# A routed mixture of experts: the turning of the token tiles regrouped from two halves per iteration to one set of four, one iteration ahead

### What does this kernel compute?

```python
def layer0_ffn(x, gate_w, gate_b, w1, b1, w2, b2, ln_g, ln_b):          # E = 8 experts, D = 128, F = 512
    logits = (x @ gate_w + gate_b) / TEMP
    keep = one_hot(top_k(logits, 2).indices, E).any(-2)
    gate_probs = softmax(where(keep, logits, -inf))
    h = gelu(einsum('bsd,edf->bsef', x, w1) + b1)
    out = einsum('bse,bsed->bsd', gate_probs, einsum('bsef,efd->bsed', h, w2) + b2)
    return layernorm(out) * ln_g + ln_b

def layer1_ffn(x, wg, w1, w3, w2):                                       # E = 8, H = 128, inner width 256
    topk_w, topk_idx = top_k(softmax(x @ wg.T), 2)
    expert_w = sum(one_hot(topk_idx, E) * (topk_w / sum(topk_w))[..., None], axis=1)
    y = einsum('tei,ehi->teh', silu(einsum('th,eih->tei', x, w1)) * einsum('th,eih->tei', x, w3), w2)
    return einsum('te,teh->th', expert_w, y)

x = L0_attn_x                                                            # (4, 1024, 128) float32
x = x + 0.5 * layer0_ffn(layernorm(x), ...)
x = x + state_space(layernorm(x), ...)
x = x + 0.5 * layer0_ffn(layernorm(x), ...)
x = x + 0.5 * layer1_ffn(layernorm(x), ...)
x = x + rwkv(layernorm(x), ...)
x = x + 0.5 * layer1_ffn(layernorm(x), ...)
return x
```

### What does the change do?

The four tiles of an iteration are turned in one go after the first tile of the iteration before, and ScalarE copies them in one instruction of 512 columns; before, there were two goes and two copies of 256 columns. `xsT` becomes two buffers of four tiles (before: two of two). SyncE issues the tile load of two iterations on ahead of the iteration's four weight loads; before, behind them. In the one iteration before each part, where the load must wait for the part's tokens, it stays behind the weight loads. The condition that a tile load waits on (`turned`) moves with the turning, and the start values of `h_ready` are now eight in both kinds of layer.

```diff
--- before.py
+++ after.py
@@ -405,7 +405,7 @@
 
         xs = L.sb("xs", [P, 2 * BODY, D])
         pause = L.sb("pause", [P, SUB])
-        xsT = [L.sb(f"xsT{k}", [P, SET, P]) for k in range(2)]
+        xsT = [L.sb(f"xsT{k}", [P, BODY, P]) for k in range(2)]
         weights = L.sb("weights", [P, BODY, WIDE if any_gelu else FF])
         hid = L.sb("hid", [P, RING, FF if any_gelu else FI])
         sil = L.sb("sil", [P, BANKS, FI]) if any_swiglu else None
@@ -492,7 +492,7 @@
         @block.sync
         def _(sp):
             table_of = {"gelu": res.get("w1"), "swiglu": res["s13"]}
-            used_of = {"gelu": hid_ready, "swiglu": h_ready}
+            used_of = {"gelu": (hid_ready, BANKS), "swiglu": (h_ready, 2 * BODY)}
 
             def load(i, stage):
                 at = i - ITER0[stage]
@@ -509,19 +509,25 @@
             def body(i, stages, needs=None, loads=True):
 
                 now, fills, loading = stages
+                used, given = used_of[kinds[now]]
+
+                def load_tiles():
+                    sp.wait_ge(turned, i + 1)
+                    sp.wait_ge(loaded, i * 16 + 32)
+                    sp.sem_inc(held, 1)
+                    load(i + 2, loading)
+
+                if loads and not needs:
+                    load_tiles()
                 experts = experts_of(i + 1)
                 for j in range(BODY):
-                    sp.wait_ge(used_of[kinds[now]], i * BODY + (j + 1 + BANKS))
+                    sp.wait_ge(used, i * BODY + (j + 1 + given))
                     sp.sem_inc(held, 1)
                     fill(j, experts[j], kinds[fills])
                 if needs:
                     sp.wait_ge(sent[needs], SENT[needs])
                     sp.wait_ge(table_ready, needs + 1)
-                if loads:
-                    sp.wait_ge(turned, i * 2 + 2)
-                    sp.wait_ge(loaded, i * 16 + 32)
-                    sp.sem_inc(held, 1)
-                    load(i + 2, loading)
+                    load_tiles()
 
             if start:
                 start(sp)
@@ -594,21 +600,21 @@
                 pe.matmul(counts[p][:, w:2 * w], res["before"][:, :], chosen, start=True, stop=True)
                 pe.matmul(counts[p][:, 2 * w:3 * w], res["ones"][:, :], chosen, start=True, stop=True).then_inc(counted, 1)
 
-            def turn_set(k, half, i, odd):
+            def turn_tiles(i, odd):
 
                 pe.wait_ge(loaded, i * 16 + 16)
-                pe.wait_ge(set_ready, k + 1)
-                for j in range(SET):
-                    last = pe.transpose(turn[:, j * P:(j + 1) * P], xs[:, odd * BODY + half * SET + j, :], ident[:, :])
+                pe.wait_ge(set_ready, i + 1)
+                for j in range(BODY):
+                    last = pe.transpose(turn[:, j * P:(j + 1) * P], xs[:, odd * BODY + j, :], ident[:, :])
                 last.then_inc(turned, 1)
 
-            def first_products(s, j, i):
-                if j % SET == 0:
-                    pe.wait_ge(set_ready, i * 2 + (j // SET + 2))
+            def first_products(s, j, i, odd):
+                if j == 0:
+                    pe.wait_ge(set_ready, i + 2)
                 pe.wait_ge(weights_ready[j], i * 16 + 16)
                 pe.wait_ge(hid_ready, s + 1)
                 for c in range(FF // P):
-                    last = pe.matmul(hb[j][:, c * P:(c + 1) * P], weights[:, j, c * P:(c + 1) * P], xsT[j // SET][:, j % SET, :],
+                    last = pe.matmul(hb[j][:, c * P:(c + 1) * P], weights[:, j, c * P:(c + 1) * P], xsT[odd][:, j, :],
                                      start=True, stop=True)
                 last.then_inc(h_ready, 1)
 
@@ -631,13 +637,11 @@
                 expert_of = lambda d: pe.snap((word >> (3 * (u * BODY + d))) & (E - 1), min_val=0, max_val=E - 1)
                 for j in range(BODY):
                     s = i * BODY + j
-                    if j == 0:
-                        turn_set(i * 2 + 1, 1, i, odd)
-                    first_products(s, j, i)
+                    first_products(s, j, i, odd)
                     if not (first and j < LAG):
                         second_products(s - LAG, (j - LAG) % BODY, expert_of(j), now if j >= LAG else was)
-                    if j == 2 and not last:
-                        turn_set(i * 2 + 2, 0, i + 1, 1 - odd)
+                    if j == 0 and not last:
+                        turn_tiles(i + 1, 1 - odd)
                     for part in beside.get(j, []):
                         part()
                 if first:
@@ -648,7 +652,7 @@
 
 
             pe.sem_inc(xt_used, XT)
-            pe.sem_inc(h_ready, 2 * SET)
+            pe.sem_inc(h_ready, 2 * BODY)
             pe.sem_inc(out_ready, RING)
             for p in range(EARLY):
                 for q in range(QUADS[p]):
@@ -660,7 +664,7 @@
             pe.wait_ge(table_ready, 1)
             if weights_in:
                 pe.wait_ge(weights_in, 48)
-            turn_set(0, 0, 0, 0)
+            turn_tiles(0, 0)
             at = lambda f, *a: [lambda: f(*a)]
             beside = {("gelu",): {0: {2: at(turn_tokens, 2, 0), 3: at(turn_tokens, 2, 1)},
                                   1: {0: at(turn_tokens, 2, 2), 2: at(logits, 2, 0) + at(logits, 2, 1) + at(logits, 2, 2)},
@@ -689,19 +693,19 @@
                 {upto(p): (lambda p=p: pe.wait_ge(table_ready, p + 1)) for p in range(1, NPARTS)}, word_of)
             if later_weights:
                 pe.wait_ge(hid_ready, NTILES + BANKS)
-                pe.wait_ge(set_ready, NTILES // SET + 1)
+                pe.wait_ge(set_ready, ITERS + 1)
                 later_weights["transposes"](pe, unused)
 
 
         @block.scalar
         def _(act):
-            def copy_set(k, half):
-                act.wait_ge(turned, k + 1)
-                act.wait_ge(h_ready, k * SET + SET)
-                act.copy(xsT[half][:, :, :], turn[:, 0:SET * P].rearrange("p (j d) -> p j d", j=SET)).then_inc(set_ready, 1)
+            def copy_tiles(i, odd):
+                act.wait_ge(turned, i + 1)
+                act.wait_ge(h_ready, i * BODY + BODY)
+                act.copy(xsT[odd][:, :, :], turn[:, :].rearrange("p (j d) -> p j d", j=BODY)).then_inc(set_ready, 1)
 
             def nonlinear(s, j, kind):
-                act.wait_ge(h_ready, s + 1 + 2 * SET)
+                act.wait_ge(h_ready, s + 1 + 2 * BODY)
                 if kind == "gelu":
                     act.wait_ge(out_ready, s + 1)
                     for c in range(CH[kind]):
@@ -732,14 +736,13 @@
                 act.wait_ge(xt_used, n + 1)
                 act.copy(xT[:, n % XT, :], early[p][q][:, :]).then_inc(xt_copied, 1)
 
-            def body(i, first, last, beside, _ready, now, was):
+            def body(i, first, last, beside, ready, now, was):
+                _none, _u, odd = ready
                 for j in range(BODY):
                     s = i * BODY + j
-                    if j == 0:
-                        copy_set(i * 2 + 1, 1)
                     nonlinear(s, j, now)
-                    if j == 2 and not last:
-                        copy_set(i * 2 + 2, 0)
+                    if j == 0 and not last:
+                        copy_tiles(i + 1, 1 - odd)
 
                     if (j - LAG) % SET == 0:
                         k = (j - LAG) // SET - 1
@@ -756,7 +759,7 @@
                 for q in range(QUADS[p]):
                     copy_tokens(p, q)
             nc.scalar.preload_act_table(ACT.Gelu if gelu else ACT.Silu)
-            copy_set(0, 0)
+            copy_tiles(0, 0)
             at = lambda f, *a: [lambda: f(*a)]
             beside = {("gelu",): {0: {2: at(copy_tokens, 2, 0), 3: at(copy_tokens, 2, 1)},
                                   1: {0: at(copy_tokens, 2, 2)},
```

### What did one profiled run look like?

One profiled execution on the slowest core, in us unless ns is written; L12 is line 12 of the kernel. 1 busy time (PEld: TensorE's weight loads), 2 busy tenths in 40 slices (PEclk: granted clock), 3 DMA queues, 4 the chain that ended last, 5 costly groups with the idle time before them and its releaser, 6 DMA issues. The chain is left out here.

```text
span 1385.3 us, 28079 instructions
## 1 busy us (share of the span) xinstructions
PE 1019.1 (74%) x6835; PEld 853.5 (62%) x6836; DVE 767.3 (55%) x2839; ACT 561.1 (41%) x1653; POOL 821.9 (59%) x800
## 2 busy tenths in 40 slices
PE   2599988537745899998765774099879875589882
PEld 2499988523345899987765674034343435588882
DVE  4434425358673344657373533359977977465542
ACT  1256656546514566663231222143165131233331
POOL 3668673731037676778854687454626643788674
PEclk9999999868858899999897988599999995799996
DMA  8858787400013566766654574000000000578884
GB/s 237 282 184 257 234 249 227 127 14 0 0 62 124 199 227 222 224 221 211 207 175 153 180 228 144 23 0 0 1 0 0 0 0 12 179 246 267 268 250 133
DMA packets 198795, 199.74 MB, mean 144 GB/s; under 512 B 22213, under 2 KB 140311, under 8 KB 198679
## 3 DMA queue, kind: packets, MB, share of 16 engines
q1 hardware_dynamic: 123138, 136.22, 28.9%
q0 software_dynamic: 16384, 33.59, 8.5%
q10 hardware_dynamic: 59156, 28.57, 7.2%
HBM read 52.44 MB, written 49.02 MB: 73 GB/s over the span
## 5 line engine op out<-in xcount | busy, mean ns | idle before, releaser
L611 PE MATMUL gelu_hb<-gelu_xsT,gelu_weights 128*128 128x128 f32 x2208 | 306.0, 284 | 8.2 <-issue 7.9
L611 PEld LDWEIGHTS gelu_hb<-gelu_xsT,gelu_weights 128*128 128x128 f32 x2208 | 281.8, 200 | 9.1 <-issue 8.4
L708 ACT ACTIVATE gelu_hid<-gelu_hb,gelu_weights 128x128 f32<-128x128 f32 x736 | 210.4, 370 | 123.1 <-PE gelu_hb L611 115.7
L1190 POOL DMA_INDIRECT slots_x<-gelu_xn,gelu_index x160 | 157.1, 982 | 92.7 <-DVE gelu_index L920 46.9
L622 PE MATMUL gelu_ob<-w,gelu_hid 128*128 x1472 | 198.1, 279 | 0.0
L622 PEld LDWEIGHTS gelu_ob<-w,gelu_hid 128*128 128x128 f32 x1472 | 183.1, 196 | 0.0
L960 DVE TENSOR_TENSOR gelu_ys<-gelu_ob,bias 128x128 f32<-128x128 f32 x184 | 51.6, 290 | 223.1 <-PE gelu_ob L622 205.8
L602 PE MATMUL gelu_turn<-ident,gelu_xs 128*128 128x128 f32 x276 | 59.0, 298 | 84.9 <-DMA gelu_xs<-slots_x 69.4
L1851 POOL TENSOR_TENSOR rwkv_tw<-rwkv_tw,rwkv_qr 128x512 f32<-128x512 f32 x64 | 79.4, 1273 | 52.8 <-DVE rwkv_tw L1810 43.9
L701 ACT COPY gelu_xsT<-gelu_turn 128x256 f32<-128x256 f32 x138 | 51.8, 375 | 133.5 <-PE gelu_turn L602 132.6
L1199 POOL DMA_INDIRECT gelu_xn<-slots_y,gelu_index x88 | 86.5, 983 | 26.6 <-issue 22.0
(11 more groups left out here) (372 smaller groups left out, 2071.6 us busy)
## 6 DMA issues: line engine op xcount, KB each, us to landing
gelu_weights<-w SPq DMA_DIRECT2D x184, 258.0 KB
gelu_weights<-s SPq DMA_DIRECT2D x92, 256.0 KB
swiglu_weights<-s SPq DMA_DIRECT2D x92, 256.0 KB
gelu_xs<-slots_x SPq DMA_DIRECT2D x69, 256.0 KB
slots_y<-gelu_ys ACTq DMA_DIRECT2D x138, 128.0 KB
swiglu_xs<-slots_x SPq DMA_DIRECT2D x23, 256.0 KB
slots_y<-swiglu_ys ACTq DMA_DIRECT2D x46, 128.0 KB
slots_x<-zeros SPq DMA_DIRECT2D x2, 1984.0 KB, 12.6
```

Of the source, the lines that this page charges most:

```text
L611: last = pe.matmul(hb[j][:, c * P:(c + 1) * P], weights[:, j, c * P:(c + 1) * P], xsT[j // SET][:, j % SET, :], start=True, stop=True)
L708: last = act.activation(hid[:, j % RING, c * P:(c + 1) * P], hb[j][:, c * P:(c + 1) * P], ACT.Gelu, bias=weights[:, j, FF + c:FF + c + 1])
L1190: pool.indirect_dma_start(slots_x[:, :], bass.IndirectOffsetOnAxis(index[p][:, k, g:g + 1], 0), tokens[p][:, g, :], None).then_inc(sent[p] ...
```

### How long did it take before?

| what | value |
|---|---|
| time, median of 3 | 1385.53 us (1385.14 to 1386.91) |
| time of the profiled execution | 1387.06 us |
| span of the profiled execution | 1385.3 us |
| granted TensorE clock, mean | 0.88 |
| TensorE matmuls busy | 1019.1 us (74%) |
| GpSimd busy | 821.9 us (59%) |
| VectorE busy | 767.3 us (55%) |
| ScalarE busy | 561.1 us (41%) |

### Did it help?

The kernel now needs 2.6% more time.

The changed kernel took 1421.89 us, median of 8 (1417.89 to 1425.60), beside 1385.74 us for the kernel before in the same comparison: ratio 1.0263, 95% interval 1.0244 to 1.0282. It is slower by about 36 us.

What follows compares the result with a forecast made beforehand. Inside the mixtures TensorE was taken to set the pace, held up most by tile loads. Short waits gone (-27), part starts (+15) and mixture starts (+6) gave -6 us, near 1379 us, range 1364 to 1396 us.

Steps and rivals of the forecast that it cites:

- Short waits: In the mixtures' steady stretches, TensorE's short waits for tile loads should go: 38 us together, counted as 27 us gained.
- Part starts: At each part's start, products of two tiles come after the token wait: four times about 3.7 us, 15 us lost.
- four waits that were counted: TensorE's waits of 17.1, 10.6, 10.9 and 4.2 us, taken as loads waiting for tokens at part starts.
- The strongest way to be slower: At part starts not exposed before: say five more at 3.7 us, time 1397 us; slower was given 0.30.
- Mixture starts: At a mixture's start the second tile load is asked for earlier: some 2 us three times, 6 us lost.
- The copy: On ScalarE, which has time, one copy in place of two brings nothing.

### Why was the prediction wrong?

The changed kernel took 1421.9 us beside 1385.7 us, 2.6% slower; 1379 us had been forecast, with a range up to 1396 us. The main cause: at each of the 13 starts of a part, the tile load still goes out behind four weight loads, while TensorE asks for its tiles after the first tile of the next iteration and no longer after the third. TensorE then stands still until the load has landed. The 13 starts cost 44.7 us in the two traces and the starts of the mixtures 6.6 us, of which some 21 us came back elsewhere; -27 + 15 + 6 = -6 us had been forecast. With the place of the turning, and of the copy that follows it, as the only difference, after the first tile or after the third, the kernel took 1420.7 us or 1379.3 us (ratios to the kernel before 1.0257 and 0.9951), both with a second semaphore that spares SyncE the wait for a landing.

- **Short waits: right in kind, too large.** The forecast had TensorE set the pace and its short waits for tiles go with the change. They did go when the load was put ahead of the weights. They were counted as 38 us, by taking the longest wait away from each stretch. But more of the rest were part starts: in the kernel before, single pauses of 8.67 us at 666 us, 3.0 us at 1227 us and 2.39 us at 83 us. Without these some 24 us were to be had. Forecast as gained were 27 us; the difference of the two traces outside of part and mixture starts gives some 21 us, after a new loss of 3.5 us in an iteration in which TensorE waits 5.4 us for VectorE.
- **Part starts: the step that failed.** The loss was taken as four starts at 3.7 us, 15 us, because only waits that could be seen before were thought to be lengthened. All 13 pay, 1.6 to 6.3 us each, 3.4 us on average: the price was about right, the count was not. Of the four waits that were counted, two (10.9 and 4.2 us) were not part starts at all but the starts of a mixture. And of the waits at part starts that the kernel before did have, the largest, 18.2 us up to 455 us, lies outside the stretches that were looked at, and those of 8.67, 3.0 and 2.39 us were taken for short waits that go.
- **Where the tokens were late** (seven parts), the reasoning held: TensorE reaches its wait two tiles sooner, and those products come behind it. Waits of 17.1 and 10.6 us became 21.9 and 15.1 us. The price was 2.1 to 4.9 us, 3.1 us on average, beside the 3.7 us forecast; only two of the seven had been counted.
- **Where the tokens had long been sent** (six parts, 17 to 68 us ahead), the forecast had no cost. It compared more than an iteration of time, which the change gives to the loads it moves, with the old two tiles, and did not ask how long the 13 loads have that it does not move. They have none: issued when the last tile before is done with, asked for at once. At one of them, in the middle mixture, the transposes had begun 4.10 us behind the issue with no idle time; with the change they began 2.95 us behind it, 2.54 us of it idle, and the 16 products behind the pause took 1.44 + 1.92 us in place of 2 x 1.06, at a granted clock of 0.65. This agrees in direction with the Trainium skill, "TensorE: Matmul & The Clock Gate", section "HAM oscillation — how this bites in real kernels", where a wait for a DMA makes the next matmuls start at half rate; here the mean granted clock right behind the pause was 0.65, between the two levels. Putting only these loads ahead of the weights took the kernel to 1403.3 us, 18.6 us less than the change; leaving all loads behind the weights took it, in a single run, to 1655.6 us, 3.2 us for each of the 73 more.
- **The strongest way to be slower** was this mechanism, "further part starts become exposed", with five more and 1397 us. It was nine more than the four counted, and the likeliest case, as every part load stays behind.
- **Mixture starts:** 6 us forecast, 6.6 us in the traces. **The copy,** one in place of two, was rightly worth nothing: with the tile loads ahead and a second semaphore, the kernel took 1379.3 us with four tiles turned and copied in one go after the third tile, and 1379.8 us with the two halves of the kernel before.

A second cost, which the forecast did not have either, showed only in the experiments. With only the order of the loads changed, and the turning as it was, the kernel took 1402.3 us, slower by 1.0%. At a part start SyncE issues the part's tile load behind the weights and the next one ahead of them, and waited for the first to land before issuing the second; the weight loads stood behind that wait, in one such place 4.5 us later than in the kernel before (153.83 us beside 149.37 us). With one semaphore for the loads of even and one for those of odd iterations the wait goes, and the kernel took 1379.8 us. In the whole change this wait costs nothing, since TensorE stands still at the same time: 1420.7 us without it, 1421.9 us with it. The Trainium skill, "DMA: Bandwidth & Descriptors", section "🔬 Anatomy of one DMA — SWDGE (gpsimd) path", describes transfers issued from GpSimd and says that the waiting for a semaphore is done by the issuing sequencer and never by the DMA engines. For these loads, issued from SyncE, the traces agree that the wait stands in the issuing queue: two tile loads took SyncE 5.43 us from the first issue to the end of the second with the wait and 1.41 us without it.

What stays open: each step in the table mixes a pause, the slower products behind it and late weights. The runs give sums and not the shares: 18.6 us for the six starts whose tokens are there, and 41 us for the place of the turning at all starts together.

### What carries over to other kernels?

When a load is moved ahead and its consumer with it, look for the iterations in which the load is not moved: their slack is the old slack less what the consumer gained, and here it went from two tiles to none. Count all such places in the program, and not only those in which the profile before shows a wait. A wait in an in-order issuing queue is paid by whatever stands behind it, so when the order of issue changes at a border, check what the old waits now hold up; and undo parts one at a time in both orders, since one cost can hide another (moving the turning back gained 12 us with SyncE's wait for the landing in place and 41 us without it).

### What did the hardware show that was not expected?

A pause of TensorE of only 2.5 us, after a stretch at a granted clock of 1.00, was followed by 3.4 us at a mean of 0.65, in the change and again in the change with two semaphores (2.63 us idle, then again 0.65 over 3.4 us, with 1.45 and 1.92 us for what takes 1.06 us each). At this place the slower clock cost the first 16 products 3.36 - 2.12 = 1.24 us, about half of the pause again.
